# Local attention of a token-routing layer: rotary halves exchanged by a transfer, scores in 64x64 tiles of the array

**Trace summary.** How to read it: one execution, slowest core, us unless ns; L and a number is a source line. 1 busy time by engine, 2 the same in 40 slices (tenths; PEclk the granted TensorE clock), 3 DMA queues, 4 the chain that set the end, 5 groups by cost and what they waited for, 6 DMA issues and landing times.

```text
span 797.7 us, 13286 instructions
## 1 busy us (share of the span) xinstructions
PE 692.6 (87%) x4349; PEld 509.9 (64%) x4349; DVE 415.8 (52%) x1218; ACT 379.6 (48%) x1150; POOL 328.9 (41%) x519
## 2 busy tenths in 40 slices
PE   6998899988897789999998899999999878766882
PEld 3654344445464668778887689899899634366772
DVE  3662979866525577778886233534434243361112
ACT  3464444445543456765555344444445434523551
POOL 0000234310001388888887146767566200005761
PEclk9698999997999899999999889999999979967996
DMA  9900112100000000000000000000000000026883
GB/s 383 402 24 1 54 50 56 53 1 1 2 1 1 1 2 1 1 2 1 1 1 2 1 1 2 1 2 1 1 1 2 0 1 0 2 77 213 253 244 119
DMA packets 11171, 39.15 MB, mean 49 GB/s; under 512 B 2032, under 2 KB 4088, under 8 KB 10464
## 3 DMA queue, kind: packets, MB, share of 16 engines
q1 hardware_dynamic: 9632, 35.29, 12.4%
q0 software_dynamic: 1472, 3.02, 1.4%
HBM read 34.93 MB, written 3.38 MB: 48 GB/s over the span
## 4 chain that ended last, share of the span: by engine, by line
PE 68%; DVE 11%; POOL 7%; ACT 6%; issue 5%; DMA 3%; SPq 0%; DVEq 0%; POOLq 0%; ACTq 0%
PE ps L714 60%; PE ps L1029 3%; PE ps L817 3%; POOL arena L2360 2%; POOL arena L2375 2%; DMA arena<-token_rows,index 1%; ACT ln L2026 1%; ACT ln L2027 1%; DVE arena L1458 1%; DVE small L1457 1%; POOL ln L2375 1%; POOL arena L2364 1%; ACT arena L2057 1%; ACT arena L2143 1%; DMA z<-in_x 1%
## 5 line engine op out<-in xcount | busy, mean ns | idle before, releaser
L714 PE MATMUL ps<-arena 128*128 128x128 f32 (+7 forms) x980 | 130.9, 346 | 26.2 <-DVE arena L1977 8.2
L714 PEld LDWEIGHTS ps<-arena 128*128 128x128 f32 (+5 forms) x980 | 101.8, 184 | 51.0 <-DVE arena L1458 12.4
L2375 POOL TENSOR_SCALAR arena<-arena,small 128x128 f32<-128x128 f32 (+1 forms) x160 | 92.3, 588 | 65.2 <-DVE small L1690 62.8
L714 PE MATMUL ps<-arena,w_1f 128*128 128x128 f32 (+3 forms) x416 | 91.3, 354 | 1.3 <-ACT arena L2177 1.0
L2336 POOL TENSOR_TENSOR arena<-arena 128x512 f32<-128x512 f32 x18 | 28.8, 1600 | 136.1 <-DVE arena L1539 136.1
L714 PEld LDWEIGHTS ps<-arena,w_1f 128*128 128x128 f32 (+1 forms) x416 | 64.4, 191 | 17.3 <-issue 12.1
L714 PE MATMUL ps<-y,shared_w 128*128 128x512 f32 x148 | 68.9, 609 | 1.9 <-DVE arena L1511 1.3
L714 PE MATMUL ps<-y,w_1f 128*128 128x256 f32 x256 | 67.8, 392 | 2.0 <-DVE ln L1656 2.0
L2409 POOL DMA_INDIRECT arena<-token_rows,index x23 | 22.4, 974 | 98.0 <-issue 98.0
L1656 DVE TENSOR_TENSOR ln<-ps,const 128x512 f32<-128x512 f32 x64 | 44.0, 687 | 31.2 <-PE ps L714 16.0
L2375 POOL TENSOR_SCALAR ln<-ln,small 128x128 f32<-128x128 f32 (+1 forms) x80 | 46.5, 592 | 25.9 <-DVE small L1690 24.5
(11 more groups left out here) (325 smaller groups left out, 1503.7 us busy)
## 6 DMA issues: line engine op xcount, KB each, us to landing
arena<-in_L SPq DMA_DIRECT2D x23, 514.0 KB, 5.0
w_1f<-in_L1f SPq DMA_DIRECT2D x1, 7168.0 KB, 30.4
arena<-expert_weights SPq DMA_DIRECT2D x8, 512.0 KB, 4.0
shared_w<-in_L SPq DMA_DIRECT2D x1, 2884.0 KB, 13.8
const<-in_const SPq DMA_DIRECT2D x1, 1437.0 KB
token_rows<-z SPq DMA_DIRECT2D x5, 256.0 KB, 2.6
null_sel<-in_null_sel SPq DMA_DIRECT2D x1, 1024.0 KB, 32.8
w_h<-in_hash SPq DMA_DIRECT2D x1, 1024.0 KB, 36.0
```

Of the source, the lines that this page charges most:

```text
L714: return nc.tensor.matmul(o, l, r, start=start, stop=stop, skip_group_check=True)
L2375: P.tensor_scalar(p[:, c0:c0 + m], p[:, c0:c0 + m], r, None, ALU.mult).then_inc(f1["nrm"], 1)
```

**Timings so far.**

| what | value |
|---|---|
| time, median of 3 runs | 794.65 us (792.76 to 798.98) |
| the profiled execution | 799.49 us; its span 797.7 us |
| mean granted TensorE clock | 0.928 of full speed |
| busy share of the span | TensorE 87%, weight loads 64%, VectorE 52%, ScalarE 48%, GpSimd 41% |
| chain that ended last | TensorE 68%, VectorE 11%, GpSimd 7%, ScalarE 6% |
| load of the layer's weights | 7168 KB, one transfer |

**Computes.**

```python
B, S = 2, 512            # tokens; 16 heads of 64; windows of W = 64
xn = layernorm(x)
q, k, v = split(xn @ w_qkv.T)              # 1024 columns each
def rotate_half(x):
    x1, x2 = jnp.split(x, 2, axis=-1)
    return jnp.concatenate([-x2, x1], axis=-1)
q = q * cos + rotate_half(q) * sin
k = k * cos + rotate_half(k) * sin
# each window of 64 queries looks at its own and the previous window's keys
sim = jnp.einsum('bhnqd,bhnkd->bhnqk', bq, bk) * DIM_HEAD ** (-0.5)
sim = jnp.where(allow, sim, NEG)           # causal, at most W back
attn = softmax(sim); out = attn @ bv;  local_out = out @ w_lo.T
# beside it: 20 rounds of coordinate descent and a top-k choose tokens,
# grouped attention works on the chosen ones, and both results are added
```

**Modification.** The swapped weights are gone. A piece is one product of 512 tokens (4 pieces per unit). ScalarE copies it from PSUM into a buffer of a ring of three; four transfers of 32 partitions each write it into a second buffer with the halves of each head exchanged; VectorE multiplies the two by cosine and by sine; GpSimd adds them into the queries or the keys. Queries are plain, with no zeros: the scores of the two heads are two products of 64 rows and 64 columns of the array each, at other rows and other columns, and the columns alternate with the window. Each local step has its own PSUM bank for scores, in turn of two, and the maximum is scheduled in the pair of the scores; the exponential stays two steps later. The mixed values are stored in another order that the output product reads. The weights' transfer is smaller by 1024 KB.

```diff
-L1F_COLS = {"q": IN1, "qr": IN1, "k": IN1, "kr": IN1, "vo": 2 * IN1, "gqk": 2 * G * IN1, "gvo": 2 * G * IN1}
+L1F_COLS = {"q": IN1, "k": IN1, "vo": 2 * IN1, "gqk": 2 * G * IN1, "gvo": 2 * G * IN1}
...
-ROPE_PIECES = LOCAL_PIECES = 8
-QS = S // 2
-
-
-
-START_AT = [None, None, None, None, 0, 1, 2, 4]
-SECOND_AT = [5, 6, 7, 9, 10, 11, 13, 15]
-PIECES_AT = [1, 3, 5, 7, 9, 11, 13, 15]
+ROPE_PIECES = LOCAL_PIECES = 4
+
+ROPE_RING = 3
+BEFORE_W = 2 * 2 * S
+
+
+
+START_AT = [None, None, 0, 1]
+SECOND_AT = [3, 6, 9, 12]
+PIECES_AT = [0, 4, 8, 12]
...
-LOCAL_READ_LAG, ADD_LAG, ROUTED_READ_LAG = 2, 3, 1
+READ_LAG, SCALE_LAG, ADD_LAG = 1, 4, 5
...
         half_blocks[at].append((1, kind, *which))
-        half_blocks[at + lag].append((0, "read", *which))
-        if lag == LOCAL_READ_LAG:
+        half_blocks[at + READ_LAG].append((0, "read", *which))
+        if local:
+            half_blocks[at + SCALE_LAG].append((0, "scale", *which))
...
-        out += pair("best", i - BEST_LAG)
+        out += pair("soft", i - BEST_LAG)
+        out += [x for x in pair("best", i - BEST_LAG) if STEPS[x[1]][0] >= LOCAL_UNITS]
         out += pair("score", i)
+        out += [x for x in pair("best", i) if STEPS[x[1]][0] < LOCAL_UNITS]
         out += pair("turn", i - TURN_LAG)
...
-        lb = [a.take(B * NW * 128 + B * S) for _ in range(2)]
-        qbd = [t[:, 0:B * NW * 128] for t in lb]
-        kk = [t[:, B * NW * 128:B * NW * 128 + B * S] for t in lb]
+        lb = [a.take(max(2 * T, 3 * ROUTED_Q)), a.take(2 * T)]
+        qq = [t[:, 0:T] for t in lb]
+        kk = [t[:, T:2 * T] for t in lb]
...
+        plain = [w_1f[:, 0:S], w_1f[:, 2 * S:3 * S], ropes[0]]
+        swapped = [w_1f[:, S:2 * S], w_1f[:, 3 * S:4 * S], ropes[1]]
...
         def scores(i):
 
+            if STEPS[i][0] < LOCAL_UNITS:
+                return ps[:, 4 + i % 2, 0:256]
             return ps[:, 4 + i // 2 % 2, i % 2 * 256:(i % 2 + 1) * 256]
...
+        def local_mixed(u, b, h):
+
+            quarters = mixed[u % 2].rearrange("p (n w q) -> p w n q", n=4, q=W)[:, b * 4:(b + 1) * 4]
+            return quarters[:, :, 0:4:3, :] if h == 0 else quarters[:, :, 1:3, :]
...
+            for k in range(ROPE_PIECES * LOCAL_UNITS):
+                sp.wait_ge(*read_out(PROJ_NO[k // ROPE_PIECES, k % ROPE_PIECES]))
+                if k >= 1:
+                    sp.wait_ge(f1["swapped"], 16 * 4 * k)
+                for r in range(4):
+                    sp.dma_start(swapped[k % ROPE_RING][r * 32:(r + 1) * 32, :],
+                                 plain[k % ROPE_RING][(r ^ 1) * 32:(r ^ 1) * 32 + 32, :]).then_inc(f1["swapped"], 16)
...
-                        q, r = ("q", "qr") if piece // 2 % 2 == 0 else ("k", "kr")
-                        t0 = piece // 4 * S + piece % 2 * QS
-                        tokens = y[:, t0:t0 + QS]
-                        mm(slot(n)[:, 0:QS], WF(q)[:, f], tokens)
-                        mm(slot(n)[:, QS:S], WF(r)[:, f], tokens).then_inc(f1["proj"], 1)
+                        mm(slot(n), WF("qk"[piece % 2])[:, f], half(y, piece // 2)).then_inc(f1["proj"], 1)
...
-                        pe.wait_ge(f1["rope"], ROPE_PIECES * u + 4 * (b + 1))
+                        pe.wait_ge(f1["rope"], ROPE_PIECES * u + 2 * (b + 1))
...
-                    if i >= 4 and i % 2 == 0:
-
-                        pe.wait_ge(f1["max"] if STEPS[i - 3][0] < LOCAL_UNITS else f1["exp"], i - 2)
+                    if i >= 2 and i % 2 == 0:
+                        if u < LOCAL_UNITS or i - 4 < UNIT_END[LOCAL_UNITS - 1]:
+                            pe.wait_ge(f1["max"], i if u < LOCAL_UNITS else UNIT_END[LOCAL_UNITS - 1])
+                        else:
+                            pe.wait_ge(f1["exp"], i - 2)
                     o = scores(i)
                     if u < LOCAL_UNITS:
-                        k0 = b * S + max(w - 1, 0) * W
-                        last = mm(o[:, 0:nk], qbd[u % 2][:, (b * NW + w) * 128:(b * NW + w + 1) * 128],
-                                  kk[u % 2][:, k0:k0 + nk])
+
+
+                        t0, k0 = b * S + w * W, b * S + max(w - 1, 0) * W
+                        for h in range(2):
+                            r, c = h * W, (h + w) % 2 * W
+                            last = mm(o[c:c + W, 0:nk], qq[u % 2][r:r + W, t0:t0 + W], kk[u % 2][r:r + W, k0:k0 + nk])
...
-                def rope(u, piece):
-
-                    dve.wait_ge(f1["proj"], projected_no(u, piece))
-                    r = ROPE_PIECES * u + piece
-                    if r >= 2:
-                        dve.wait_ge(f1["rope"], r - 1)
-                    V.tensor_tensor(ropes[r % 2], slot(PROJ_NO[u, piece]),
-                                    C("rope")[:, piece % 2 * S:(piece % 2 + 1) * S], ALU.mult)\
-                        .then_inc(f1["projc"], 1)
+                def scale(u, piece):
+
+                    k = ROPE_PIECES * u + piece
+                    dve.wait_ge(f1["swapped"], 16 * 4 * (k + 1))
+                    V.tensor_tensor(plain[k % ROPE_RING], plain[k % ROPE_RING], C("rope")[:, 0:S], ALU.mult)
+                    V.tensor_tensor(swapped[k % ROPE_RING], swapped[k % ROPE_RING], C("rope")[:, S:2 * S], ALU.mult)\
+                        .then_inc(f1["scale"], 1)
...
+                def local(u, piece):
+
+                    k = ROPE_PIECES * u + piece
+                    act.wait_ge(f1["proj"], projected_no(u, piece))
+                    if k >= ROPE_RING:
+                        act.wait_ge(f1["rope"], k - ROPE_RING + 1)
+                    A(plain[k % ROPE_RING], slot(PROJ_NO[u, piece]), ACT.Identity).then_inc(f1["projca"], 1)
...
-                for u in range(2):
-                    last = P.memset(qbd[u], 0.0)
-                last.then_inc(f1["zero"], 1)
-                pool.wait_ge(f1["zero"], 1)
...
-                    t = ropes[piece % 2]
-                    pool.wait_ge(*read_out(PROJ_NO[u, piece]))
+                    k, b = ROPE_PIECES * u + piece, piece // 2
+                    x = [plain[k % ROPE_RING], swapped[k % ROPE_RING]]
+                    pool.wait_ge(f1["scale"], k + 1)
                     if u >= 2:
 
                         pool.wait_ge(f1["score"], UNIT_END[u - 2])
-                    b, half_no = piece // 4, piece % 2
-                    if piece // 2 % 2 == 0:
-                        c0 = b * NW * 128 + half_no * 2 * QS
-                        for h in range(2):
-                            r = slice(h * W, (h + 1) * W)
-                            dst = qbd[u % 2][r, c0:c0 + 2 * QS].rearrange("p (w h q) -> p w h q", h=2, q=W)[:, :, h, :]
-                            x = [t[r, k * QS:(k + 1) * QS].rearrange("p (w q) -> p w q", q=W) for k in range(2)]
-                            link(P.tensor_tensor(dst, x[0], x[1], ALU.add))
-                        P.engine_nop().then_inc(f1["rope"], 1)
-                    else:
-                        c0 = b * S + half_no * QS
-                        P.tensor_tensor(kk[u % 2][:, c0:c0 + QS], t[:, 0:QS], t[:, QS:S], ALU.add)\
-                            .then_inc(f1["rope"], 1)
+                    P.tensor_tensor(half((qq if piece % 2 == 0 else kk)[u % 2], b), x[0], x[1], ALU.add)\
+                        .then_inc(f1["rope"], 1)
```

More of the change, by code:

```diff
@@ L215, in l1f_schedule, with piece @@
     before = []
-    def piece(at, kind, which, lag):
+    def piece(at, kind, which, local=False):
         if at is None:
-            before.extend([(kind, *which), ("read", *which)])
-            if lag == LOCAL_READ_LAG:
-                before.append(("add", *which))
+            before.extend([(kind, *which), ("read", *which), ("scale", *which), ("add", *which)])
             return
         half_blocks[at].append((1, kind, *which))
-        half_blocks[at + lag].append((0, "read", *which))
-        if lag == LOCAL_READ_LAG:
+        half_blocks[at + READ_LAG].append((0, "read", *which))
+        if local:
+            half_blocks[at + SCALE_LAG].append((0, "scale", *which))
             half_blocks[at + ADD_LAG].append((0, "add", *which))
@@ L231, in l1f_schedule @@
         for p, at in enumerate([START_AT, SECOND_AT][u] if u < 2 else PIECES_AT):
-            piece(None if at is None else first + at, "proj", (u, p), LOCAL_READ_LAG)
+            piece(None if at is None else first + at, "proj", (u, p), True)
     last = UNIT_FIRST[LOCAL_UNITS - 1]
@@ L238, in l1f_schedule @@
             at = UNIT_FIRST[u - 1] + (FIRST_ROUTED_AT if u == LOCAL_UNITS else ROUTED_PIECES_AT)[p]
-            piece(at, "proj", (u, p), ROUTED_READ_LAG)
+            piece(at, "proj", (u, p))
     hot = 0
@@ L305, in reader @@
         return {"gather": "scalar", "cib": "scalar", "flip": "vector", "nulls": "vector", "resflip": "vector"}[piece]
-    return "vector" if u < LOCAL_UNITS or piece == 1 else "scalar"
+    return "vector" if u >= LOCAL_UNITS and piece == 1 else "scalar"
 READ_OUT = [(reader(*x), sum(reader(*p) == reader(*x) for p in PIECES[:i + 1])) for i, x in enumerate(PIECES)]
```

(28 more changed lines are left out.)

22 lines of the change are left out of this document (10 added, 12 removed).

**Predicted.** TensorE was taken to bound the eight local units, VectorE with waits after the change: 794.65 us less 17.6 saved plus 5 for the slower start gave 782; the forecast was 783 us, range 769 to 799.

**Outcome.** Slower: a run takes 4.5% more time than it did.

| | before | after |
|---|---|---|
| time, median | 796.75 us (4 runs, 792.76 to 798.98) | 831.67 us (4 runs, 830.88 to 836.29) |
| ratio | 1 | 1.045, 95% interval 1.0407 to 1.0493 |
| profiled span | 797.7 us | 829.1 us |
| mean granted TensorE clock | 0.928 | 0.902 |
| first local scores start at | 272.5 us | 277.6 us |

At the eighth unit the kernel is 32.9 us behind, at the end 31.4: before and behind the local steps nothing of weight has changed. Of the 40.1 us at the seventh unit, 17.9 are there when the first unit ends, 12.2 come with the second and third, 10.0 with the next four; 7.2 are won back between the seventh unit and the eighth, where the kernel before took 34.3 us and this one 27.2. The local steps of the kernel before thus reach to its eighth output product at 471.5 us, and not only to about 430.

What follows compares the result with a forecast made beforehand.

Steps and rivals of the forecast that it cites:

- the projections' work halves, and the tiles overlap: Local units, TensorE: projections fall from 7.0 to 3.5 us per unit; overlapping score tiles cost 3.5 us or less.
- GpSimd's addition: Local units, GpSimd: 32 double-width additions of some 1.45 us replace 96 of 0.74; 8.9 us per unit become 5.8.
- a unit is as long as its fullest engine is busy, plus little: Eight local units: each goes from 19.2 us, bound by TensorE, to about 17, bound by VectorE with waits.
- The step: Eight local units: 19.2 us each by TensorE becomes about 17 by VectorE with waits, saving 17.6 us in all.
- the slower start: First pieces, before the first score: copy, transfer and multiplication in series lose about 5 us.
- the transfer's wait: Local units: VectorE stands before each of 32 multiplications for the transfer, 0.2 to 0.3 us, counted only on the slow side.
- its slow case: Local units: score tiles run serially (+3.5 us per unit), VectorE waits for transfers; with slower start about 807 us.
- the scores cost less or the same: Local units, TensorE: scores double in number, but their tiles overlap, so they cost 3.5 us per unit or less.

**Why the prediction was wrong.**

The forecast was 783 us, within 769 to 799, faster by over 1% with 0.58. It measured 831.67 us against 796.75, a ratio of 1.045.

**The main cause is the chain that exchanges the halves.** Without its 128 transfers (the halves are then not exchanged), and all else as changed, the kernel took 814.5 us, 2.5% or 20 us less. With two steps to a score bank and the maximum a pair later, as in the kernel before, removing them took it from 830.5 to 805.0 us, by the ratios to the kernel before 2.9% or 23 us, where the whole loss is 4.5%. A piece is copied by ScalarE (0.60 us), then come four issues of 0.60 us, one after another, and the last transfer has landed 2.0 us after its issue began: 4.4 us from the copy to the multiplication, which is scheduled three steps behind the copy, 3.8 us at the 20.5 us per 16 steps of the kernel before. VectorE runs in order and stood 22.8 us before these multiplications from 270 to 480 us, and maxima and reciprocals stood behind them. With the multiplications three steps later from the second unit on, and every transfer still made, these waits fell to 5.1 us and the time to 818.1 us. So it was latency, not bandwidth (all transfers together moved 39 to 52 GB/s in these stretches, and 40 to 52 with the late multiplications).

Where the loss arises, by the start of the output product of a unit and by the span, in one profiled execution of each kernel (us behind the kernel before; a few us of such a number are chance):

| kernel | unit 1 | unit 3 | unit 7 | span |
|---|---|---|---|---|
| as changed | 17.9 | 30.1 | 40.1 | 31.4 |
| multiplications three steps later | 15.0 | 23.6 | 29.3 | 19.1 |
| without transfers | 6.9 | 19.8 | 20.8 | 10.9 |
| without transfers, score banks and schedule of before | 4.0 | 8.7 | 8.9 | 6.8 |

**Right: the projections' work halves, and the tiles overlap.** TensorE's time in the projections fell from 67.8 to 42.6 us, and eight score instructions of a pair are done in 0.45 us. GpSimd's addition was put at 1.45 us and took 1.29.

**Wrong: a unit is as long as its fullest engine is busy, plus little.** The step said that a unit of 19.2 us by TensorE would be about 17 us, bound by VectorE with waits, and so 17.6 us would be saved. The 19.2 us is itself short: the units of the kernel before took 20.1 to 24.1 us. The step added up busy times and left out the round: maximum, exponential, reciprocal, normalisation, turn, copy, value, each on another engine, with one or two pairs in flight. In the changed kernel TensorE was busy 29 to 32 of 40 us and no engine was full, and units took 21.7 to 29.1 us. Even without transfers and with the score banks and schedule of before a unit took 21.1 us, with TensorE busy 36.3 of 40 us, and the kernel 805.0 us, still 0.87% longer than the kernel before: the halved projections gained nothing. That the round's length bounds these units is what their waits point to; no run with more pairs in flight tested it.

**Wrong in size: the slower start.** It was put at 5 us. The first scores do start 5.1 us late (277.6 instead of 272.5 us). But the second batch's pieces follow the same way, one after the other, and their scores start only at 293.1 us. TensorE idled 10.5 us before the first and 6.2 before the second, and at the end of the first unit the kernel was 17.9 us behind, more than half of the 31.4 it lost in all. Without the transfers it was 6.9 us behind there. So 11 of the 20 us that the transfers cost lie in the first unit.

**Wrong in size: the transfer's wait.** The prediction priced it only in its slow case, at 0.2 to 0.3 us for each of 32 pieces, 8 us in all. The waits named in the trace alone are 22.8 us, 0.7 per piece, and the removal of the transfers is worth 20 to 23 us, the start included.

**Wrong: the scores cost less or the same.** The prediction took the overlap as the whole cost. With the change's scores alone in the kernel before (tiles, plain queries and a bank per step), a pair of steps took 2.06 us instead of 1.98, with a gap of 0.09 us as the array goes into the tiles and 0.05 more in the first product behind them, and the kernel took 802.0 us, 0.55% (0.28 to 0.81) more than the kernel before. How that divides between tiles and banks stays open. The saved additions of GpSimd and the clearings of the block-diagonal tile did not show in the time.

**Left out: a bank per step ties TensorE and VectorE together.** With two score banks for two steps, TensorE may start a pair's scores only when the maxima of the pair before are taken, and VectorE's maximum now stands in its program in the same pair as the scores. With banks and schedule as before, and no transfers, the kernel took 805.0 instead of 814.5 us: 1.1%. With the transfers, the same edit gave 0.75% with intervals that overlap. The price of the bank alone can be higher, because the edit also puts a head's scores always in the same columns of the array: the eight score instructions of a pair then take 0.65 us instead of 0.45. VectorE's waits for the scores (40.9 us from 270 to 450 us, 13.5 with the banks of before) are no measure of it: with the change's scores alone they were 48.0 us, in a kernel only 0.55% longer.

**Left out: two engines that hold each other up.** Before, VectorE multiplied out of PSUM. Now both its inputs lie in SBUF, and a GpSimd instruction that meets it waits: the longest normalisation went from 0.93 to 1.84 us, with a median of 0.60 in both. With the multiplications reading PSUM again (and no transfers) the longest was 0.86 us and the time 807.6 us, against 814.5 with them in SBUF. But the intervals of the two (ratios 1.0046 to 1.0192 and 1.0156 to 1.0242) overlap, and the whole lead is there when the first unit ends, in which two pieces were also moved: 7.2 us then, 4.5 at the seventh unit. So the hold-up is shown, and a price of it in time is not.

**Left out: the clock.** The prediction took TensorE's times at the granted clock of 1.00. From 268 to 300 us the grant was 0.64 (before: 0.91), from 300 to 340 us 0.76 (0.99), and from 340 to 380 us 0.85 (1.00), after TensorE had waited; at the lower level of 1.2 GHz four projection instructions took 3.78 us (at 278.3) instead of 1.88 (at 265.3). What this costs by itself was not measured: in the runs it comes and goes with the waits.

From the kernel before to the changed one, the runs make a path whose steps add up to the 4.5% because they share their ends: 0.87% for the new projections and the score tiles together (copy, wide pieces, operands in SBUF, tiles), 2.9% for the transfers, 0.75% for the bank per step and its schedule. In the other order the transfers are 2.5% and the banks 1.1%. How the 0.87% is divided stays open.

**What to carry to other kernels.**

Where several engines pass small results round in a ring, work taken from the full engine buys only the distance to the round trip; estimate that trip (each operation's time, its place in each engine's program and the pairs in flight) before counting the saved work. In an engine that runs its program in order, what reads a transfer's result belongs behind the transfer's whole way, copy and issues included, and not behind its landing time alone; moving the reader three steps later gave back 13.6 of 34.9 us here. At the start of such a stage its whole way is paid, once for every piece that the next work waits for: 17.9 us here by the end of the first unit, where 5 had been put down. Before moving an operand of VectorE from PSUM to SBUF, look at what GpSimd does at that moment.

**What the runs showed of the hardware.**

- An issue of one transfer of 32 partitions of 2 KB took 0.60 us of the queue's engine, four of them 2.41 us, more than the 2.0 us to landing of the last.
- 64x64 tiles of the array in other rows and columns run side by side: eight float32 instructions of 128 columns in 0.45 us where four tiles take turns; in two tiles and one bank, with a head always in the same columns, they took 0.65 us, and no run takes tiles and bank apart. But the array lost 0.09 us going into the tiles and 0.05 after them, so a pair of steps with tiles was no shorter than with one 128x128 product over zeros (2.06 against 1.98 us).
- VectorE with both inputs in SBUF and GpSimd exclude each other: 1.91 us for two GpSimd instructions of 0.44 each, and 1.14 us for a VectorE instruction of 0.15. With one input in PSUM the longest normalisation was 0.86 us.
- The granted clock fell to 0.64 over a stretch in which TensorE was busy 15.5 of 32 us, with less work to do than before.
